# One decoder layer on one core: the start-up order, the second half's SiLU, and the order of the last additions

## The chip, the core and the metric

The kernel runs on one core of one Trainium2 chip. The core has five engines with an instruction queue each, which run in parallel and meet at semaphores only: TensorE (PE; its weight loads are listed as PEld), VectorE (DVE), ScalarE (ACT), GpSimd (POOL), and SyncE (SP), which only issues DMAs here. Every engine takes its own instructions strictly in the order in which they were written. The metric is device microseconds of one execution.

## The reference, cut to what matters

```python
x = _layernorm(x + attn(x, weight_qkv, weight_proj))   # 4 batches of 256 tokens, 256 wide
x = _layernorm(x + mamba(ctx_1024, x, ...))             # z = x: the gate
x = _layernorm(x + ffn(x, W_up, W_down, W_gate, W_expert))

# attn: 16 heads of 128 in 4 key/value groups, causal softmax, projection back to 256
# mamba: 256 channels, 16 states
u  = silu(conv4(in_proj_w @ hidden) + conv_b)
dt_low, Bm, Cm = split(x_proj_w @ u)
dt = softplus(dt_proj_w @ dt_low + dt_proj_b)
state = state * exp(dt * A) + (dt * u) * Bm             # a scan over the 256 tokens
y  = (state . Cm + D * u) * silu(z)
# ffn: relu(x @ W_up) @ W_down + sum(softmax(top 2)) * (x @ W_expert)
```

## The kernel before, in words

The work is an order written out by hand for every engine. Its unit is the step `s` = 0 to 16. Step `s` belongs to attention group `i = s` (batch `i // 4`, key/value group `i % 4`, four heads), whose scores, row maxima and exponentials are made there, while group `j = s - 1` gets its transposes, its product with V and its projection, and group `s + 1` its Q, K and V.

TensorE's step: `scores_top` and two `scores_bottom` (L435 to L448), then `transposes(j, 0)` (L460), the three units of `qkv_unit(s + 1, n)` into the one bank `w_ps` (L371 to L373; each waits until ACT has copied the last one out), between them `project(j - 1, 1)` (L486), the other transposes and `pv` (L472), then `project(j, 0)`. `scores_top(i)` waits for the copy of group `i`'s K and V (`kv_copy`, L756) and for all eight exponentials of group `i - 1` (L767, L772), as both share the score banks.

DVE: `row_max` (L1050), `invert_sums` (the reciprocal of the softmax sums, L1054), then the scan. The scan is cut into 32 tiles of 128 x 1024, eight for each batch (two states, two channel halves, 256 tokens). A tile is `drive_in` (dt*u*B, L1074), `scan` (L1082) and `times_c` (L1091). `scan_tiles(s)` tells which tiles a step has: one in step 1, two in most others. ACT makes each tile's decay (`scan_decay`, four exponentials, L802). POOL scales the group's exponentials by the reciprocal sums (`scale_rows`, eight instructions, L1442); TensorE's transposes wait for it. POOL also issues the DMAs that sum the tiles into `y_sb` in memory (`accumulate`, L1431), one after the other, and one per batch that adds `D*u` (L1427), ahead of the tile `SKIP_AT[b] + 1`. `skip(c)` multiplies `u` by D in place first. `gate(b)` (L1115; for batch 0 with `fold_first`, L1113) reads the finished `y_sb`.

Ahead of step 0 stand TensorE's input projection and ACT's and DVE's four-tap convolution, for two token halves `c` = 0, 1 (two channel halves `j` each). `conv_silu(c)` makes `u` with ACT's Silu, whose table is another than the one with the exponential and the logarithm (`preload_act_table_set`, L914). `x_proj(c)` and `dt_proj(j, c)` on TensorE (L498, L506), `dt_copy`, `soft_exp`, `soft_log` on ACT and `series`, `softplus`, `dt_u` on DVE make dt for a half. `x_low` (L1480) splits the tokens of batches 1 to 3 into a high and a low float16 part, `wq_low` (L1031) the weights.

After step 16 comes the last batch's end. TensorE projects the last group in two token halves (`last_project(a)`, L666). DVE's `add_last(a)` (L1325) adds half `a`, takes its moments and subtracts the mean; POOL's `last_factor` raises the variance to the power -0.5; ACT's Silu (L1001) makes the gate. `fold_last` (L1105, L1108) waits for the last summing DMA and finishes `y`; `gate_last(a)` (L1336) multiplies. TensorE transposes the product (L695), DVE adds it to the residual (L1355). `idle_products(n)` (L672) are `n` products of which nothing is used, in `WARM = (4, 2)`: four behind the gated transposes, two ahead of `up`.

Of the kernel before, what the change touches and what calls it, by code (L numbers as in the profile page):

```python
# [13 lines left out]
P = 128  # L14
# [30 lines left out]
FIRST_TILES = ([], [0], [1, 2], [3, 4], [5, 6], [7, 8], [9, 10], [11, 12], [13, 14, 15])  # L45
# [10 lines left out]
def decay_tiles(s, place):  # L56

    tiles = scan_tiles(s)
    if s == 1:
        return {"middle": [0], "end": [1]}.get(place, [])  # L60
# [14 lines left out]
WARM = (4, 2)  # L75
# [14 lines left out]
SKIP_AT = (4, 4, 4, 1)  # L90
# [31 lines left out]
def decoder_kernel(nc, xT, x, wqkvT, wpT, ctxT, inT, conv_w, conv_b, xprojT, dtT, dt_b, A_log, D_skip,  # L122
                   upT, downT, gateT, expert, out):
    bc_rows = nc.dram_tensor("bc_rows", (2, B, NS * S), F32, kind="Internal").ap()
    with ExitStack() as ctx:
# [30 lines left out]
        cb = sb("cb", [P, DT])  # L156
        xp_w = sb("xp_w", [P, DT, DTR + 2 * NS])
# [85 lines left out]
        in_done, tap_done, conv_done, u_done = sem("in_done"), sem("tap_done"), sem("conv_done"), sem("u_done")  # L243
        xp_done, xdbl_done, dtp_done, dt_out = sem("xp_done"), sem("xdbl_done"), sem("dtp_done"), sem("dt_out")
# [3 lines left out]
        skip_done, zero_done = sem("skip_done"), sem("zero_done")  # L248

# [44 lines left out]
        def _(sp):  # L294
# [51 lines left out]
            sp.wait_ge(xdbl_done, 2)  # L346
            store_rows(1)
# [18 lines left out]
        def _(pe):  # L366
# [124 lines left out]
            def x_proj(c):  # L491
                pe.wait_ge(u_done, 2 * c + 2)
# [100 lines left out]
            for s in range(NG):  # L593
# [6 lines left out]
                if s == 0:  # L600
                    x_proj(0)
                if j >= 0:
# [31 lines left out]
                if s == 2:  # L634
                    dt_proj(1, 1)
# [56 lines left out]
            for j in range(2):  # L692
                pe.wait_ge(last_gated, j + 1)
# [5 lines left out]
            idle_products(WARM[0])  # L699
# [5 lines left out]
            idle_products(WARM[1])  # L705
# [28 lines left out]
        def _(act):  # L734
# [23 lines left out]
            def conv_silu(c):  # L758
                for j in range(DT):
                    act.wait_ge(conv_done, 3 * (2 * c + j + 1))  # L760
                    act.activation(u[:, j, half(c)], conv[:, j, half(c)], ACT.Silu, bias=cb[:, j:j + 1]).then_inc(u_done, 1)
# [147 lines left out]
            conv_silu(0)  # L909
            xdbl_copy(0)  # L910
            q_copy(1, 0)
            conv_silu(1)
            q_copy(1, 1)
            act.preload_act_table_set("natural_log_exp_and_others")  # L914
            act.activation(a_mat[:], a_mat[:], ACT.Exp).then_inc(a_exp, 1)

            for s in range(NG):
# [40 lines left out]
                if s == 1:  # L958
                    xdbl_copy(1)
# [580 lines left out]
```

## Time and profile before

| | us |
|---|---|
| median of 3 runs | 302.99 (302.7 to 304.75) |
| the profiled execution | 306.21 |
| its span, first to last instruction | 304.4 |

| engine | busy us | share of the span |
|---|---|---|
| PE | 283.1 | 93% |
| PEld | 242.2 | 80% |
| DVE | 258.8 | 85% |
| ACT | 223.0 | 73% |
| POOL | 154.5 | 51% |

The shares are means over the whole span. With PE at 93% what counts is where PE stands still or runs at the lower clock, and which engine sets the pace between.

### The profile page before, as it was taken

Reading aid. Unit: us, or ns where it says so; the run is one execution under the profiler, and the core shown is the slowest. Engines: PE = TensorE matmul, PEld = TensorE weight load, DVE = VectorE, ACT = ScalarE, POOL = GpSimd, SP = SyncE. Lnnn points to the kernel's source line nnn. Section 1 sums busy time; section 2 is a strip of 40 time slices with the busy share of each in tenths; the row PEclk is TensorE's granted clock in tenths of the full one; section 3 lists DMA queues with packets and bytes.
Section 4 is the critical chain, followed back from the end, with each engine's and each line's share of the span. In section 5 each row is a group of like instructions: output and inputs, shape, how many; then the busy total and the mean of one; then the engine's idle time right before and its main releaser. Section 6 shows DMA issues by size and latency. Waiting matters only on the chain. (4 is left out here: it accounts for less than half of the span.)

```text
span 304.4 us, 5414 instructions
## 1 busy us (share of the span) xinstructions
PE 283.1 (93%) x1872; PEld 242.2 (80%) x1872; DVE 258.8 (85%) x328; ACT 223.0 (73%) x640; POOL 154.5 (51%) x184
## 2 busy tenths in 40 slices
PE   3996899999998999999999999999999999899693
PEld 2753768879897897899888988898888988698463
DVE  0298499969999999995998999995989999996756
ACT  2348989687887689697778689797877897957224
POOL 2391609891934982937246754665493714422100
PEclk9999799999999999999999999999999999999869
DMA  7998400197474736564668635856757265538002
GB/s 226 330 363 250 180 0 11 57 253 185 95 187 82 192 70 165 106 173 104 161 151 198 148 106 131 203 107 149 173 139 203 38 152 124 109 71 167 7 0 69
DMA packets 18955, 42.89 MB, mean 141 GB/s; under 512 B 3305, under 2 KB 9969, under 8 KB 18929
## 3 DMA queue, kind: packets, MB, share of 16 engines
q0 software_dynamic: 5264, 15.73, 28.3%
q1 hardware_dynamic: 13664, 26.82, 27.2%
q8 instruction: 15, 0.25, 0.3%
q14 instruction: 12, 0.09, 0.1%
HBM read 25.64 MB, written 1.18 MB: 88 GB/s over the span
## 5 line engine op out<-in xcount | busy, mean ns | idle before, releaser
L1442 POOL TENSOR_SCALAR e_sb<-e_sb,rsum 128x128 f32<-128x128 f32 x120 | 102.8, 1123 | 16.9 <-DVE rsum L1054 16.9
L1082 DVE TENSOR_TENSOR_SCAN wqkv_f<-decay,wqkv_f 128x1024 f32<-128x1024 f32 x32 | 75.6, 2362 | 1.4 <-ACT decay L802 0.4
L1431 POOL DMA_DIRECT2D y_sb<-wqkv_f x27 | 23.5, 869 | 75.4 <-DMA y_sb<-wqkv_f 41.3
L486 PE MATMUL proj_ps<-wp_f,o_sb 128*128 128x256 f32 x240 | 57.0, 380 | 0.0
L802 ACT ACTIVATE decay<-dt,a_mat 128x255 f32<-128x255 f32 x128 | 54.0, 498 | 0.8 <-DVE dt L1243 0.8
L486 PEld LDWEIGHTS proj_ps<-wp_f,o_sb 128*128 128x128 f32 x240 | 43.3, 190 | 5.5 <-issue 0.8
L1050 DVE TENSOR_REDUCE negmax<-s_ps 128x2 f32<-128x512 f32 (+1 forms) x48 | 31.4, 681 | 15.0 <-PE s_ps L438 13.9
L371 PE MATMUL w_ps<-xT_hi,wqkv_hi 128*128 128x256 f16 x150 | 41.0, 273 | 1.6 <-ACT q_sb L750 1.6
L1074 DVE TENSOR_TENSOR wqkv_f<-du,b_row 128x1024 f32<-128x1024 f32 x32 | 42.3, 1322 | 0.0
L373 PE MATMUL w_ps<-xT_hi,wqkv_lo 128*128 128x256 f16 x150 | 40.9, 273 | 0.0
L372 PE MATMUL w_ps<-xT_lo,wqkv_hi 128*128 128x256 f16 x150 | 40.9, 273 | 0.0
L1091 DVE TENSOR_TENSOR wqkv_f<-wqkv_f,c_row 128x1024 f32<-128x1024 f32 x28 | 36.0, 1286 | 0.9
L472 PE MATMUL o_ps<-pt_sb,kv_sb 128*128 128x256 f32 x120 | 36.1, 382 | 0.0
L781 ACT ACTIVATE pt_sb<-pt_ps 128x384 f32<-128x384 f32 x60 | 29.5, 492 | 5.7 <-PE pt_ps L460 5.6
L787 ACT ACTIVATE o_sb<-o_ps 128x512 f32<-128x512 f32 x30 | 17.9, 595 | 20.2 <-PE o_ps L473 20.0
L448 PE MATMUL s_ps<-kv_sb,q_sb 128*128 128x256 f32 x128 | 32.5, 384 | 0.0
L460 PE MATMUL pt_ps<-ident,e_sb 128*128 128x128 f32 x180 | 29.7, 274 | 2.9 <-ACT pt_sb L781 1.5
L772 ACT ACTIVATE e_sb<-s_ps,negmax 128x256 f32<-128x256 f32 x64 | 30.4, 498 | 0.3 <-DVE negmax L1050 0.3
L460 PEld LDWEIGHTS pt_ps<-ident,e_sb 128*128 128x128 f32 x180 | 21.6, 141 | 6.8 <-POOL e_sb L1442 1.8
L750 ACT ACTIVATE q_sb<-w_ps 128x512 f32<-128x512 f32 x30 | 18.1, 603 | 11.7 <-PE w_ps L373 11.7
L448 PEld LDWEIGHTS s_ps<-kv_sb,q_sb 128*128 128x128 f32 x128 | 22.2, 194 | 3.9
L473 PEld LDWEIGHTS o_ps<-pt_sb,kv_sb 128*128 128x128 f32 x120 | 22.8, 190 | 3.1
(219 smaller groups left out, 542.3 us busy)
## 6 DMA issues: line engine op xcount, KB each, us to landing
y_sb<-wqkv_f POOLq DMA_DIRECT2D x27, 512.0 KB, 5.1
b_row<-bc_rows SPq DMA_DIRECT2D x16, 512.0 KB, 4.5
c_row<-bc_rows SPq DMA_DIRECT2D x16, 512.0 KB, 4.4
wp_f<-in_wpT SPq DMA_DIRECT2D x1, 2048.0 KB, 12.8
wqkv_f<-in_wqkvT SPq DMA_DIRECT2D x1, 1536.0 KB, 7.5
resid<-in_x SPq DMA_DIRECT2D x1, 1024.0 KB, 5.1
y_sb<-u POOLq DMA_DIRECT2D x4, 256.0 KB, 4.1
wqkv_f<-in_wqkvT SPq DMA_DIRECT2D x1, 768.0 KB, 8.1
```

The costliest lines, as they stand in the source:

```text
L371: pe.matmul(o, lh, rh, start=k == 0, stop=False)
L372: pe.matmul(o, lh, rl, start=False, stop=False)
L373: m = pe.matmul(o, ll, rh, start=False, stop=k == n - 1)
L448: m = pe.matmul(o[:, n, :], q_sb[:, q0:q0 + P], kv_sb[:, i % 3, 0:S], start=False, stop=True, skip_group_check=True)
L460: m = pe.transpose(pt_ps[:, n * P:(n + 1) * P], e_sb[:, i % 2, h, n * P:(n + 1) * P], ident[:])
L472: pe.matmul(o, kv_sb[:, i % 3, S:S + D], p_t[:, 0:S], start=True, stop=False, skip_group_check=True)
L486: m = pe.matmul(proj_ps[:, a * HID:(a + 1) * HID], o_sb[:, h, a * P:(a + 1) * P], wp_f[:, g * QPG + h, :], start=g == h == a == 0, stop=g ...
L802: e = act.activation(decay[:, t % RING, at + 1:at + S], dt[:, j, b * S + 1:(b + 1) * S], ACT.Exp, scale=a_mat[:, j, 2 * m + n:2 * m + n + 1])
L1074: dve.tensor_tensor(four(drive[:, t % 2, :]), du[:, :, tokens(b)].unsqueeze(1).broadcast_to((P, 2, DT, S)), rows.unsqueeze(2).broadcast_to ...
L1082: dve.tensor_tensor_scan(h_st[:, t % RING, :], decay[:, t % RING, :], drive[:, t % 2, :], 0.0, ALU.mult, ALU.add).then_inc(scan_done, 1)
L1091: dve.tensor_tensor(h if m else y_sb[:, b % 2, :, :, :], h, rows.unsqueeze(2).broadcast_to((P, 2, DT, S)), ALU.mult).then_inc(hc_done, 1)
L1442: pool.tensor_scalar(e, e, rsum[:, i % 2, 2 * h + n:2 * h + n + 1], 1.0, ALU.mult, ALU.mult).then_inc(e_scaled, 1)
```

## The change

It has two parts that don't touch each other.

**The start.** On DVE the maxima of group 0 come ahead of the second half's convolution taps. On ACT the second half's `conv_silu` is gone: the table with exponential and logarithm is loaded behind the first half's Silu, and the second half's Silu is made later of exponential, logarithm and exponential (`conv_exp` and `conv_log` in step 1, `conv_sigmoid` in step 2) and of a multiplication on DVE (`conv_out`, two instructions, in step 2). `neg_cb` is the negated bias for it. `kv_copy(1)` moves behind the exponentials of group 0. Tile 0 of the scan moves from step 1 to step 2. `x_proj(1)` moves from step 1 to step 2 and `dt_proj(j, 1)` from step 2 to step 3, with their copies. `x_low` moves from POOL in step 1 to DVE in step 1, with a third of `wq_low`. `skip` of the first half moves from POOL in step 2 to ACT in step 4, and batch 0's `D*u` is added ahead of tile 7 instead of tile 5. SP loads the FFN weights ahead of storing the second half's B and C.

**The end.** `routing_weights` and `add_last(1)` come ahead of `fold_last`, and `WARM` is (3, 8, 2): three idle products between the two pairs of gated transposes, eight behind them.

```diff
-FIRST_TILES = ([], [0], [1, 2], [3, 4], [5, 6], ...
+FIRST_TILES = ([], [], [0, 1, 2], [3, 4], [5, 6], ...
-WARM = (4, 2)
+WARM = (3, 8, 2)
+SKIP_STEP = 4
-SKIP_AT = (4, 4, 4, 1)
+SKIP_AT = (6, 4, 4, 1)
...
             def x_proj(c):
-                pe.wait_ge(u_done, 2 * c + 2)
+                pe.wait_ge(u_mul if c else u_done, DT)
...
             for j in range(2):
+                if j:
+                    idle_products(WARM[0])
                 pe.wait_ge(last_gated, j + 1)
...
-            idle_products(WARM[0])
+            idle_products(WARM[1])
...
+            def conv_exp():
+                for j in range(DT):
+                    act.wait_ge(conv_done, 3 * (DT + j + 1))
+                    act.activation(sp_e[1][:, j, :], conv[:, j, half(1)], ACT.Exp, scale=-1.0,
+                                   bias=neg_cb[:, j:j + 1]).then_inc(conv_sig, 1)
+
+            def conv_log():
+                act.wait_ge(conv_sig, 2)
+                act.activation(sp_e[1], sp_e[1], ACT.Ln, bias=1.0).then_inc(conv_sig, 1)
+
+            def conv_sigmoid():
+                act.wait_ge(conv_sig, 3)
+                act.activation(sp_e[1], sp_e[1], ACT.Exp, scale=-1.0).then_inc(conv_sig, 1)
...
+            def x_low():
+                dve.wait_ge(x_rest_hi, 1)
+                for kk in range(KT):
+                    dve.tensor_tensor(xT_lo[:, kk, S:], xT_f[:, kk, S:], xT_hi[:, kk, S:], ALU.subtract).then_inc(x_rest_lo, 1)
+
+            def conv_out():
+                dve.wait_ge(neg_cb_done, 1)
+                dve.wait_ge(conv_sig, 4)
+                for j in range(DT):
+                    dve.scalar_tensor_tensor(out=u[:, j, half(1)], in0=conv[:, j, half(1)], scalar=cb[:, j:j + 1],
+                                             in1=sp_e[1][:, j, :], op0=ALU.add, op1=ALU.mult).then_inc(u_mul, 1)
...
             add_last(0)
-            fold_last()
             routing_weights(LB - 1)
             add_last(1)
+            fold_last()
             gate_last(0)
```

ACT from the second half's first tap to the end of step 0. Before, the second half's Silu stands between the copies of group 1's queries, and the exponentials (`e_sb,esum`) behind all of them:

```order
L761 ACTIVATE u<-dt,cb 128x512 x2
L808 ACTIVATE xdbl<-t_ps 40x512
L750 ACTIVATE q_sb<-w_ps 128x512
L761 ACTIVATE u<-dt,cb 128x512 x2
L750 ACTIVATE q_sb<-w_ps 128x512
L914 ACT_TABLE_LOAD
L915 ACTIVATE a_mat<-a_mat 128x32
L767 ACTIVATE e_sb,esum<-s_ps,negmax 128x128 x4
L756 ACTIVATE kv_sb<-w_ps 128x512
L772 ACTIVATE e_sb,esum<-s_ps,negmax 128x256 x4
L813 ACTIVATE sp<-pt_ps,dtb 128x512
```

And in the changed kernel:

```order
L772 ACTIVATE u<-dt,cb 128x512 x2
L941 ACT_TABLE_LOAD
L792 ACTIVATE e_sb,esum<-s_ps,negmax 128x128 x4
L833 ACTIVATE xdbl<-t_ps 40x512
L761 ACTIVATE q_sb<-w_ps 128x512
L797 ACTIVATE e_sb,esum<-s_ps,negmax 128x256 x4
L761 ACTIVATE q_sb<-w_ps 128x512
L838 ACTIVATE sp<-pt_ps,dtb 128x512
L839 ACTIVATE du<-pt_ps,dtb 128x512
L767 ACTIVATE kv_sb<-w_ps 128x512
```

The table load and the exponentials moved ahead of both query copies, and the K and V copy (`kv_sb`) to behind two of the four activations for dt.

DVE in steps 1 and 2, before, from the addition that finishes dt to step 2's second tile:

```order
L1243 TENSOR_TENSOR dt<-dt,du 128x2x512
L1247 TENSOR_TENSOR du<-dt,u 128x2x512
L1054 RECIPROCAL rsum<-esum 128x8
L1074 TENSOR_TENSOR wqkv_f<-du,b_row 128x1024
L1082 SCALAR_TENSOR_TENSOR wqkv_f<-decay,wqkv_f 128x1024
L1091 TENSOR_TENSOR y_sb<-wqkv_f,c_row 128x1024
L1050 TENSOR_REDUCE negmax<-s_ps 128x4
L1074 TENSOR_TENSOR wqkv_f<-du,b_row 128x1024
L1050 TENSOR_REDUCE negmax<-s_ps 128x2 x2
```

And in the changed kernel:

```order
L1298 TENSOR_TENSOR dt<-dt,du 128x2x512
L1097 RECIPROCAL rsum<-esum 128x8
L1302 TENSOR_TENSOR du<-dt,u 128x2x512
L1265 TENSOR_TENSOR xT_lo<-xT_f,xT_hi 128x768 x2
L1074 SCALAR_TENSOR_TENSOR wqkv_lo<-wqkv_f,wqkv_hi 128x2x768
L1093 TENSOR_REDUCE negmax<-s_ps 128x4
L1117 TENSOR_TENSOR wqkv_f<-du,b_row 128x1024
L1093 TENSOR_REDUCE negmax<-s_ps 128x2 x2
L1125 SCALAR_TENSOR_TENSOR wqkv_f<-decay,wqkv_f 128x1024
L1134 TENSOR_TENSOR y_sb<-wqkv_f,c_row 128x1024
L1097 RECIPROCAL rsum<-esum 128x8
L1271 SCALAR_TENSOR_TENSOR u<-dt,cb,sp 128x512 x2
```

Tile 0 (the row that writes `y_sb`) went behind step 2's maxima (`negmax`), with `conv_out` (the row that writes `u`) behind it; the two splits stand where the tile was.

## Rows read from the trace of the kernel before

**Rows 1.** Windows: stretch, length, PE, PEld, DVE, ACT, POOL busy, PEclk, DMA, GB/s.

```profile
66.66:113.44 46.78, 45.30 (x325) 40.14 (x324) 46.17 (x44) 37.49 (x110) 30.18 (x34) 1.00 0.58 141
123.41:284.90 161.49, 159.75 (x1099) 142.88 (x1099) 145.50 (x189) 124.34 (x370) 81.70 (x98) 1.00 0.59 135
```

**Rows 2.** Timeline of PE, steps 1 and 2: start, us, instructions, idle before.

```profile
31.52 0.58 PE L435 MATMUL s_ps<-mask_b,ident_b 128*128 128x512 bf16 x1 [3.54 <-ACT e_sb L772]
...
36.10 0.49 PE L460 MATMUL pt_ps<-ident,e_sb 128*128 128x128 f32 x3
...
42.01 1.91 PE L498 MATMUL t_ps<-u,xp_w 128*40 128x512 f32 x4
...
48.55 0.38 PE L435 MATMUL s_ps<-mask_b,ident_b 128*128 128x512 bf16 x1
...
51.61 0.49 PE L460 MATMUL pt_ps<-ident,e_sb 128*128 128x128 f32 x3
```

**Rows 3.** Windows, as rows 1, at the start of step 1's scores.

```profile
32.00:34.00 2.00, 2.00 (x11) 1.94 (x10) 0.15 (x1) 1.97 (x4) 2.00 (x6) 0.50 0.88 358
```

**Rows 4.** Timeline of ACT: the copy of group 1's K and V.

```profile
28.95 0.60 ACT L756 ACTIVATE kv_sb<-w_ps 128x512 f32<-128x512 f32 x1
```

**Rows 5.** Timeline of DVE, steps 1 to 3.

```profile
36.30 0.69 DVE L1050 TENSOR_REDUCE negmax<-s_ps 128x2 f32<-128x512 f32 x1 [0.28 <-PE s_ps L448]
...
44.69 1.23 DVE L1074 TENSOR_TENSOR wqkv_f<-du,b_row 128x1024 f32<-128x1024 f32 x1
46.02 2.29 DVE L1082 TENSOR_TENSOR_SCAN wqkv_f<-decay,wqkv_f 128x1024 f32<-128x1024 f32 x1
...
52.89 3.78 DVE L1082 TENSOR_TENSOR_SCAN wqkv_f<-decay,wqkv_f 128x1024 f32<-128x1024 f32 x1
56.71 2.48 DVE L1091 TENSOR_TENSOR wqkv_f<-wqkv_f,c_row 128x1024 f32<-128x1024 f32 x1
...
66.66 0.69 DVE L1050 TENSOR_REDUCE negmax<-s_ps 128x4 f32<-128x512 f32 x1 [2.47 <-PE s_ps L438]
```

**Rows 6.** Timeline of POOL, step 1: scaling of group 1 and `x_low`.

```profile
44.93 7.98 POOL L1442 TENSOR_SCALAR e_sb<-e_sb,rsum 128x128 f32<-128x128 f32 x8 [8.56 <-DVE rsum L1054]
52.88 5.23 POOL L1480 TENSOR_TENSOR xT_lo<-xT_f,xT_hi 128x768 f16<-128x768 f32 x2
```

**Rows 7.** Timeline of DVE: step 5's reciprocal, and step 6's fold.

```profile
103.27 0.19 DVE L1054 RECIPROCAL rsum<-esum 128x8 f32<-128x8 f32 x1
...
121.02 0.68 DVE L1113 TENSOR_TENSOR y_sb<-y_sb 128x512 f32<-128x512 f32 x1
```

**Rows 8.** The page's DMA issues: count, size, median us to landing.

```profile
y_sb<-wqkv_f POOLq DMA_DIRECT2D x27, 512.0 KB, 5.1
...
y_sb<-u POOLq DMA_DIRECT2D x4, 256.0 KB, 4.1
```

**Rows 9.** Timeline of DVE at the end.

```profile
282.38 0.69 DVE L1105 TENSOR_TENSOR y_sb<-y_sb 128x512 f32<-128x512 f32 x1 [3.22 <-DMA y_sb<-wqkv_f]
...
284.45 0.42 DVE L1325 TENSOR_TENSOR resid<-w_ps,resid 128x256 f32<-128x256 f32 x1
...
288.31 0.48 DVE L1355 SCALAR_TENSOR_TENSOR sp<-resid,rstd,s_ps 128x256 f32<-128x256 f32 x1 [0.57 <-PE s_ps L695]
```

**Rows 10.** Timeline of PE at the end.

```profile
279.46 1.98 PE L666 MATMUL w_ps<-wp_f,e_sb 128*128 128x256 f32 x8
...
283.01 1.89 PE L564 MATMUL s_ps<-xT_f,sp 128*128 128x256 f32 x8
...
288.28 1.91 PE L672 MATMUL w_ps<-wqkv_hi 128*128 128x512 f16 x4
...
292.92 1.64 PE L712 MATMUL s_ps<-sp,xT_f 128*128 128x128 f32 x8
294.39 1.06 PE L712 MATMUL w_ps<-sp,xT_f 128*128 128x128 f32 x8
```

**Rows 11.** Windows, as rows 1, around the last batch's second residual.

```profile
288.00:293.50 5.50, 4.80 (x15) 2.46 (x15) 3.98 (x11) 1.97 (x6) 0.00 (x0) 0.50 0.00 0
```

More of the change, by code:

```diff
@@ L59, in decay_tiles @@
     if s == 1:
-        return {"middle": [0], "end": [1]}.get(place, [])
+        return [0] if place == "end" else []
+    if s == 2:
+        return {"top": [1], "middle": [2, 3]}.get(place, [])
     if place == "top":
@@ L601, in _ @@
                     x_proj(0)
+                if s == 3:
+                    dt_proj(0, 1)
                 if j >= 0:
@@ L612, in _ @@
                     pv(j, 0)
+                if s == 3:
+                    dt_proj(1, 1)
                 if more:
@@ L626, in _ @@
                     qkv_unit(s + 1, 2)
+                if s == 2:
+                    x_proj(1)
                 if j >= 0:
@@ L756, in kv_copy, with conv_silu @@
                 act.activation(kv_sb[:, i % 3, :], w_ps, ACT.Copy, scale=KV_OUT).then_inc(w_free, 1)
[L758 removed]
+            def conv_silu():
                 for j in range(DT):
[L760 to L761 removed]
+                    act.wait_ge(conv_done, 3 * (j + 1))
+                    act.activation(u[:, j, half(0)], conv[:, j, half(0)], ACT.Silu, bias=cb[:, j:j + 1]).then_inc(u_done, 1)
+            def conv_exp():
[9 more added lines that the diff above has]
+                act.activation(sp_e[1], sp_e[1], ACT.Exp, scale=-1.0).then_inc(conv_sig, 1)
             def top_exp(i, h):
@@ L822, in soft_log, with skip @@
                 act.activation(dt[:, :, half(c)], sp_e[c], ACT.Ln, bias=1.0).then_inc(sp_ln, 1)
+            def skip():
+                act.wait_ge(du_done, 1)
+                for j in range(DT):
+                    act.activation(u[:, j, half(0)], u[:, j, half(0)], ACT.Copy, scale=d_col[:, j:j + 1]).then_inc(skip_done, 1)
             def norm_factor(n, b):
@@ L933, in _ @@
                     bottom_exp(i, 1)
-                if more and s:
+                if more and s > 1:
                     q_copy(s + 1, 0)
+                if s == 1:
+                    pt_copy(0, 1)
+                    soft_log(0)
+                    q_copy(2, 1)
                 if i < NG:
@@ L938, in _ @@
                     bottom_exp(i, 3)
-                if j >= 0:
+                if j >= 1:
                     pt_copy(j, 1)
+                if s == 2:
+                    conv_sigmoid()
+                if s == 3:
+                    dt_copy(1, 1)
                 phases(tail_at(ACT_TAIL, s, "0"))
-                if more and s:
+                if more and s > 1:
                     q_copy(s + 1, 1)
                 if s == 0:
+                    q_copy(1, 1)
                     dt_copy(0, 0)
+                    kv_copy(1)
                     dt_copy(1, 0)
+                    act.activation(a_mat[:], a_mat[:], ACT.Exp).then_inc(a_exp, 1)
                 if j >= 0:
                     pt_copy(j, 2)
+                if s == 1:
+                    act.wait_ge(neg_cb_done, 1)
+                    conv_exp()
                 if j >= 0:
@@ L968, in _ @@
                 if s == 2:
-                    dt_copy(1, 1)
+                    xdbl_copy(1)
                 if s == 3:
                     soft_log(1)
+                if s == SKIP_STEP:
+                    skip()
                 for t in decay_tiles(s, "end"):
@@ L1275, in _ @@
                     softplus(0)
+                    invert_sums(1)
                     dt_u(0)
@@ L1282, in _ @@
                     times_c(t0)
-                if i < NG - 1:
+                if 1 < i < NG - 1:
                     invert_sums(i)
                 phases(tail_at(DVE_TAIL, s, "a"))
+                if s == 2:
+                    conv_out()
                 if s == 4:
@@ L1293, in _ @@
                 if s == 1:
-                    drive_in(t0)
-                    scan(t0)
-                    times_c(t0)
+                    x_low()
+                    wq_low(LOW_ORDER[2])
+                    dve.wait_ge(wq_lo_done, len(LOW_ORDER))
+                    dve.wait_ge(wq1_lo_done, KT)
                 for t in rest:
@@ L1497, in _ @@
                 if s == 6:
-                    skip(1)
+                    skip()
                 if s == 9:
                     fold_halves(1)
-                if s == 1:
-                    x_low()
-                if s == 2:
-                    skip(0)
                 for t in scan_tiles(s)[1:]:
```

70 lines of the change are left out of this document (32 added, 38 removed).

## The prediction

> **What bounds the kernel now.** I read the windows by step first, then each engine's idle time, then the timelines of the start and the end. TensorE is the bound from step 6 on: from the first gated transposes to the last expert product it is busy 159.75 of 161.49 us at full clock [rows 1]. Between, in steps 3 to 5, DVE sets the pace: 46.17 of 46.78 us busy, while TensorE stands 1.5 us [rows 1]. So time can be won where TensorE waits ahead of step 1, in DVE's work of steps 1 to 5, and behind the last projection. A microsecond won on TensorE at the start reaches the end only as far as DVE, which follows through steps 2 to 5, is early by as much.
>
> At the start TensorE waits 3.54 us for group 0's last exponential before step 1's scores [rows 2]. While it waits its clock falls: in the next 2 us the granted clock is 0.50, the 1.2 GHz level [rows 3], and the scores take 36.10 - 31.52 = 4.58 us where step 2's take 51.61 - 48.55 = 3.06 [rows 2]. At the end DVE idles 3.22 us in front of the fold, until the last summing DMA has landed, and only behind the fold adds the second half of the last projection, whose moments, power, Silu and gate all follow; the second residual begins at 288.31, 3.86 us after that addition [rows 9].
>
> **The start, on TensorE.** What TensorE had to do ahead of step 1 ends at 31.52 - 3.54 = 27.98. Step 1's scores need two things more: group 0's exponentials and group 1's K and V copy. The exponentials now follow right behind the table load, without the second Silu and two query copies ahead of the first four. The copy, 0.60 us [rows 4], needs TensorE's last product, so it can end at 28.6. That one is now the later of the two: 31.52 - 28.6 = 2.9 us. With less than 1 us of standing still I take the clock to stay up, and the scores to cost 3.06: another 1.5. Step 1's scores then end at 31.65 instead of 36.10, 4.45 us early.
>
> The rest of step 1 on TensorE was 48.55 - 36.10 = 12.45 us. `x_proj(1)` leaves it (1.91) [rows 2]. What is added on ACT: the two exponentials of the convolution stand ahead of the copy that frees `o_ps`. Two activations on 512 columns like the copy of rows 4 are 1.2 us, and I put them on the path whole; their bound from below is nothing, if ACT is ahead. 12.45 - 1.9 + 1.2 = 11.75, and step 2's scores start at 43.4 instead of 48.55: 5.15 us early.
>
> **The start, on DVE.** Step 1: the third maximum ended at 37.0 and tile 0 began at 44.69 [rows 5], 7.7 us of softplus and `dt_u`, which stay. With the scores ended at 31.65 the maximum ends at 32.4, this work at 40.1. Behind it come `x_low` (two of 768 columns, at 1.23 us for 1024 [rows 5] 0.92 each) and a third of `wq_low` (1536 columns, 1.85): 3.7, so 43.8. Step 2's first scores, a third of the 3.06 us, are out at 44.5, so both are hidden by DVE's wait for them; should step 1 on TensorE be faster still, they are next.
>
> Step 2: from TensorE's 48.55 to the end of DVE's step 2 at 66.66 - 2.47 = 64.19 [rows 2, 5] DVE took 15.64 us. Added: tile 0 (1.23 + 2.29 + 1.23 = 4.75) [rows 5] and `conv_out` (two of 512 columns, half of 1.23 each: 1.25). Removed: step 2's scan of tile 1 took 3.78 instead of 2.29 and its product with C 2.48 instead of about 1.23 while POOL ran `x_low` from 52.88 for 5.23 us [rows 5, 6]; with `x_low` gone from POOL I take off 1.49 + 1.25. The sum is 15.64 + 4.75 + 1.25 - 2.74 = 18.9, and DVE ends step 2 at 43.4 + 18.9 = 62.3. Step 3's maxima began at 66.66 after 2.47 us of waiting for TensorE; TensorE would now have them 5.15 us earlier, at 61.5, so DVE is the late one and starts at 62.3: **4.3 us early**.
>
> Steps 3 to 5 hold the same tiles as before, at DVE's pace [rows 1], so the 4.3 us arrive at step 6. `x_proj(1)` waits in step 2 for `conv_out`, with TensorE's whole queue behind it; TensorE is ahead of DVE by then, which covers about 1 us. `dt_proj` is moved with it and costs TensorE the same in step 3. `skip` on ACT (two activations, 1.2 us) lies in step 4, where DVE paces. SP's weights go earlier and no row load waits for the second half's store before step 5: nothing.
>
> **The late `D*u`.** Moved ahead of tile 7, it makes POOL's step 5 a chain: scaling eight blocks (7.98) [rows 6], then the DMA of `u` (4.1), then tile 7's sum (5.1) [rows 8]: 17.2 us from step 5's reciprocal, before at 103.27, now at 99.0. It ends at 116.2. `fold_first` came at 121.02 [rows 7], now at 116.7. So it fits by 0.5 us, and is the first thing to be late. From step 6 TensorE is dense and nothing of its work changes, so 4.3 us is my value for the start. Bounds: nothing, if the fold is late by all of it, and 7 us, if TensorE's 5.15 us carry through and the 1.5 us that it stands in steps 3 to 5 go too.
>
> **The end.** The second half of the last projection ends on TensorE at 279.46 + 1.98 = 281.4 [rows 10] (all times of the end as before, to be shifted by 4.3). `add_last(1)` with its moments is four instructions, the first 0.42 [rows 9] and none longer, about 1.4 us, of which 1 us lies in the wait for the DMA at 282.38; the fold starts at 282.9 and takes about 1.4 (two additions of 0.69) [rows 9], to 284.3. Meanwhile POOL and ACT make the second gate. Behind the fold stand the first gating (0.42), the shared expert's addition (0.69) and the second gating (0.42): 285.9. TensorE is free at 283.01 + 1.89 = 284.9 [rows 10], so its first transposes start there, the three idle products fit, and the second transposes end near 286.4. The second residual begins at 286.45 instead of 288.31: **1.85 us**.
>
> The clock: from 288.0 to 293.5 it was 0.50 [rows 11], after TensorE had waited twice for the gates. Then four idle products took 1.91 [rows 10], 0.48 each, and the first `up` 294.39 - 292.92 = 1.47 us against 1.06 for the equal second one at the risen clock [rows 10]. With 3 + 8 + 2 products in the gaps TensorE stands still for under 1 us at a time, and I take the clock to hold: 0.4 us on the `up`, 0.5 on the two idle products ahead of it (0.24 each saved), and about 0.3 on four transposes, at 0.18 each by the `up`'s eight: **1.2 us**. The Trainium skill, "TensorE: Matmul & The Clock Gate", section "What's actually happening", has the low clock as the default and activity as what lifts it. By that rule the idle products are what holds the clock, in line with rows 3 and 11, both behind standing still; were they too little, the 1.2 us would be gone and the sum end at 296.9.
>
> **Sum.** 4.3 + 1.85 + 1.2 = 7.3 us. The profiled execution took 306.2, 1.8 more than its span of 304.4, and comes to 298.9. It lies 3.2 above the median; taken off that, 303.0 - 7.3 = **295.7 us**.
>
> **Rivals.** *The start is swallowed (0.24).* The fold waits for tile 7's sum, or `x_proj(1)` for `conv_out`, and 1 to 2 us of 4.3 are left. For it: 0.5 and 1 us of slack. Against: the DMA chain need not take POOL's 8 us whole. About 298.5.
>
> *The first exponentials don't get ahead (0.06).* They are moved, but ACT is held by the chain of copies and activations between, and step 1 begins as late as before; against it, the order leaves two short copies ahead of the last four. The end alone: 303.0 - 3.05 = 299.9.
>
> *The clock falls at the end all the same (0.08).* The eight products at 0.48 are 1.9 us more than four were, beside the lost 1.2; part of it fits in the wait for the normalized rows. 297 to 298.8.
>
> *TensorE paces instead of DVE (0.09).* Then 7 us at the start: 293.
>
> *POOL and DVE get in each other's way (0.05), on the other side.* Step 2 now has three tiles beside POOL's scaling. If every tile's scan and both its products are slowed as at 52.89 and 56.71 (1.5 + 2 x 1.25), that is 4 us a tile, 12 in all, 7.7 more than the start wins; less 3.05 at the end, 307.6. It decides from 7.3 us of added DVE time. Against it: tile 0 ran beside the scaling of group 1 at 1.23 and 2.29 [rows 5, 6], and POOL was the one that was slow. The Trainium skill, "SBUF — State Buffer", section "Who interferes with whom", has a DVE instruction with two SBUF inputs and a GpSimd read shut each other out, the first to start winning. By it either engine may lose, and moving `x_low` to DVE would not end the conflict.
>
> **Numbers.** The forecast has 0.48. The bounds of 8 in 10 reach from the case where TensorE paces (293, less 0.5 for a cheaper end) to the middle between the swallowed start and the end alone: 292.5 to 299.4. A measurement of this kernel tells about 1%, 3 us, from no change: faster than 300.0 are the forecast and all rivals but the last, and half of the second, 0.92; 0.05 of it goes to same, for losses of several cases at once. Faster 0.87, same 0.08, slower 0.05.
>
> **What would show it.** Right: step 1's scores start near 28.6 at full clock; step 2's scores near 43.4; scan and product of step 2 at 2.3 and 1.2 us; step 3's maxima near 62.3; step 6's fold without a wait for a DMA; the last gate ahead of the fold's end, and clock 1.00 through the second residual. Wrong: DVE waiting in `fold_first` for `y_sb`, TensorE idle at `x_proj(1)`, or DVE's tiles of step 2 over 5 us each.

## The result, and the profile after

| | before | after |
|---|---|---|
| median | 305.61 us (302.7 to 308.33, 20 runs) | 302.08 us (300.94 to 306.45, 20 runs) |
| the profiled execution | 306.21 us, span 304.4 | 300.94 us, span 299.0 |

The ratio of after to before is 0.9905, with a 95% interval of 0.9879 to 0.9932; it leaves disturbed executions out, so it isn't the quotient of the medians. The change wins 0.95%, 2.9 us of 305.6. The prediction had 7.3 us and a range that ended at 299.4: it was wrong, in its size. Its base, the median of three runs, was 302.99 us, and the median of twenty is 305.61: 2.6 of the 6.4 us by which 295.7 missed 302.08 are that base, 3.8 are the terms.

The two profiled executions differ by 5.3 us, but 1.1 us of that is not the change's: step 0's scores begin at 16.55 in the trace before and at 15.43 in the one after, and in ten more traces of either start they begin anywhere between 14.94 and 16.79, as the inputs land. So below, times of the start are counted from step 0's scores of their own trace.

The windows of the changed kernel, for the same stretches as [rows 1, 3, 11] (columns as there):

```profile
62.56:107.81 45.25, 44.34 (x315) 38.39 (x315) 44.26 (x44) 39.48 (x113) 27.94 (x33) 1.00 0.58 142
119.80:282.47 162.67, 159.97 (x1099) 142.85 (x1099) 148.63 (x194) 124.22 (x369) 85.38 (x102) 1.00 0.60 135
28.00:30.00 2.00, 2.00 (x16) 1.77 (x15) 0.86 (x2) 2.00 (x7) 2.00 (x6) 1.00 1.03 258
284.00:289.50 5.50, 4.46 (x27) 2.64 (x26) 3.79 (x11) 1.67 (x6) 0.00 (x0) 1.00 0.00 0
```

The last two are the clock terms: 1.00, the 2.4 GHz level, where [rows 3] and [rows 11] had 0.50. From the first gated transposes to the last expert product TensorE took 162.67 us, 1.18 more than before.

TensorE in steps 1 and 2 (timeline), against [rows 2]:

```profile
27.54 0.39 PE L444 MATMUL s_ps<-mask_b,ident_b 128*128 128x512 bf16 x1 [0.69 <-ACT kv_sb L767]
...
30.61 0.49 PE L469 MATMUL pt_ps<-ident,e_sb 128*128 128x128 f32 x3
...
38.91 0.67 PE L481 MATMUL o_ps<-pt_sb,kv_sb 128*128 128x256 f32 x2 [1.19 <-ACT o_sb L812]
...
42.02 0.38 PE L444 MATMUL s_ps<-mask_b,ident_b 128*128 128x512 bf16 x1
```

The wait of 3.54 us is down to 0.69, and it is the K and V copy that ends last, as forecast; the scores take 30.61 - 27.54 = 3.07 us. The two exponentials of the convolution cost the 1.2 us that they were put at (1.19 in front of L481). Step 2's scores begin 42.02 - 15.43 = 26.59 us after step 0's; the forecast was 43.4 - 16.55 = 26.85.

DVE, steps 1 to 3, against [rows 5]:

```profile
31.42 1.47 DVE L1278 TENSOR_SCALAR sp<-sp 128x1024 f32<-128x1024 f32 x1
32.92 2.53 DVE L1281 TENSOR_TENSOR sp<-sp 128x1024 f32<-128x1024 f32 x1
35.49 1.22 DVE L1284 SCALAR_TENSOR_TENSOR sp<-sp 128x1024 f32<-128x1024 f32 x1
36.63 0.69 DVE L1289 TENSOR_SCALAR sp<-sp 128x1024 f32<-128x1024 f32 x1
...
44.76 0.69 DVE L1093 TENSOR_REDUCE negmax<-s_ps 128x4 f32<-128x512 f32 x1
...
54.21 2.38 DVE L1125 TENSOR_TENSOR_SCAN wqkv_f<-decay,wqkv_f 128x1024 f32<-128x1024 f32 x1
56.62 1.23 DVE L1134 TENSOR_TENSOR wqkv_f<-wqkv_f,c_row 128x1024 f32<-128x1024 f32 x1
...
62.56 0.68 DVE L1093 TENSOR_REDUCE negmax<-s_ps 128x4 f32<-128x512 f32 x1
```

Scan and product of step 2 are at 2.38 and 1.23 us, where [rows 5] had 3.78 and 2.48: that step held. But in step 1 two operations of softplus (`sp`, the first two rows) take 1.47 and 2.53 us, where the same two took 0.68 and 1.23 before. POOL's rows (timeline) show what ran beside them:

```profile
30.88 1.47 POOL L1476 TENSOR_SCALAR wqkv_hi<-wqkv_f 128x1536 f16<-128x1536 f32 x1
...
32.92 1.47 POOL L1534 TENSOR_SCALAR xT_hi<-xT_f 128x1536 f16<-128x1536 f32 x1
```

DVE's second operation started together with POOL's second split and is longer by 1.31 us, most of that split's 1.47. The Trainium skill, "SBUF — State Buffer", section "Who interferes with whom", says that VectorE and GpSimd share a pair of ports, that the engine that issues first holds it for its whole instruction and that the other is blocked; this pair of rows agrees with it, though both begin at 32.92 and don't tell which was first. Step 2's maxima come at 44.76 without any wait: DVE's own work, longer by what the two operations grew, is now what they stand behind.

Around step 6's fold, DVE, then TensorE, then POOL, against [rows 7]:

```profile
99.75 0.20 DVE L1097 RECIPROCAL rsum<-esum 128x8 f32<-128x8 f32 x1
...
117.68 0.69 DVE L1156 TENSOR_TENSOR y_sb<-y_sb 128x512 f32<-128x512 f32 x1 [2.19 <-DMA y_sb<-wqkv_f]
```

```profile
119.80 0.66 PE L526 MATMUL t_ps<-ident,sp 128*128 128x128 f32 x4 [2.48 <-DVE sp L1170]
```

```profile
96.33 0.92 POOL L1490 DMA_DIRECT2D y_sb<-wqkv_f  x1
100.06 8.18 POOL L1501 TENSOR_SCALAR e_sb<-e_sb,rsum 128x128 f32<-128x128 f32 x8 [2.80 <-DVE rsum L1097]
108.19 1.21 POOL L1486 DMA_DIRECT2D y_sb<-u  x1
112.56 0.89 POOL L1490 DMA_DIRECT2D y_sb<-wqkv_f  x1 [3.16 <-DMA y_sb<-u]
```

DVE reaches the fold at 117.68 - 2.19 = 115.49 and waits for the sum that POOL issued at 112.56. That one waited for the transfer of `u`, and this for POOL to come through its eight scaling blocks. TensorE's 2.48 us are the same wait passed on.

The end: DVE, then TensorE, against [rows 9, 10].

```profile
279.12 0.42 DVE L1384 TENSOR_TENSOR resid<-w_ps,resid 128x256 f32<-128x256 f32 x1 [1.71 <-PE w_ps L675]
...
280.53 0.69 DVE L1148 TENSOR_TENSOR y_sb<-y_sb 128x512 f32<-128x512 f32 x1
...
283.90 0.48 DVE L1414 SCALAR_TENSOR_TENSOR sp<-resid,rstd,s_ps 128x256 f32<-128x256 f32 x1 [0.42 <-PE s_ps L706]
```

```profile
277.04 1.98 PE L675 MATMUL w_ps<-wp_f,e_sb 128*128 128x256 f32 x8
...
283.81 1.89 PE L681 MATMUL w_ps<-wqkv_hi 128*128 128x512 f16 x8
...
289.01 1.06 PE L723 MATMUL w_ps<-sp,xT_f 128*128 128x128 f32 x8
```

From the last projection's second half to the second residual it is 283.90 - 277.04 = 6.86 us; before, 288.31 - 279.46 = 8.85. The order gives 1.99 (forecast 1.85). From that residual to the second `up` it is 289.01 - 283.90 = 5.11 against 294.39 - 288.31 = 6.08: the clock gives 0.97 (forecast 1.2). The eight idle products cost 0.24 each.

### The profile page after: what moved, and what is told of

Read it like the earlier page. It is cut to its first block and busy times, and to the rows that moved or that the text cites. A ratio compares the mean times of both kernels' runs of the same rounds, so it can differ in the third digit from the quotient of the medians.

```text
span 299.0 us, 5433 instructions
## 1 busy us (share of the span) xinstructions
PE 280.2 (94%) x1879; PEld 239.3 (80%) x1879; DVE 261.0 (87%) x332; ACT 225.9 (76%) x645; POOL 159.0 (53%) x180
## 3 DMA queue, kind: packets, MB, share of 16 engines
q0 software_dynamic: 5264, 15.73, 29.0%
HBM read 25.64 MB, written 1.18 MB: 90 GB/s over the span
## 5 line engine op out<-in xcount | busy, mean ns | idle before, releaser
L1501 POOL TENSOR_SCALAR e_sb<-e_sb,rsum 128x128 f32<-128x128 f32 x120 | 114.4, 1120 | 19.6 <-DVE rsum L1097 19.6
L1125 DVE TENSOR_TENSOR_SCAN wqkv_f<-decay,wqkv_f 128x1024 f32<-128x1024 f32 x32 | 74.8, 2339 | 1.3 <-ACT decay L827 0.2
L1117 DVE TENSOR_TENSOR wqkv_f<-du,b_row 128x1024 f32<-128x1024 f32 x32 | 41.6, 1300 | 0.0
L481 PE MATMUL o_ps<-pt_sb,kv_sb 128*128 128x256 f32 x120 | 36.1, 383 | 1.2 <-ACT o_sb L812 1.2
L1134 DVE TENSOR_TENSOR wqkv_f<-wqkv_f,c_row 128x1024 f32<-128x1024 f32 x28 | 34.9, 1245 | 0.9
L812 ACT ACTIVATE o_sb<-o_ps 128x512 f32<-128x512 f32 x30 | 17.9, 597 | 20.6 <-PE o_ps L482 20.5
L792 ACT ACTIVATE e_sb<-s_ps,negmax 128x128 f32<-128x128 f32 x64 | 22.4, 361 | 5.1 <-DVE negmax L1093 5.1
```

The source lines that it names most:

```text
L481: pe.matmul(o, kv_sb[:, i % 3, S:S + D], p_t[:, 0:S], start=True, stop=False, skip_group_check=True)
L1117: dve.tensor_tensor(four(drive[:, t % 2, :]), du[:, :, tokens(b)].unsqueeze(1).broadcast_to((P, 2, DT, S)), rows.unsqueeze(2).broadcast_to ...
L1125: dve.tensor_tensor_scan(h_st[:, t % RING, :], decay[:, t % RING, :], drive[:, t % 2, :], 0.0, ALU.mult, ALU.add).then_inc(scan_done, 1)
L1134: dve.tensor_tensor(h if m else y_sb[:, b % 2, :, :, :], h, rows.unsqueeze(2).broadcast_to((P, 2, DT, S)), ALU.mult).then_inc(hc_done, 1)
L1501: pool.tensor_scalar(e, e, rsum[:, i % 2, 2 * h + n:2 * h + n + 1], 1.0, ALU.mult, ALU.mult).then_inc(e_scaled, 1)
```

## The experiments

The times are medians, the ratios against runs of the kernel before on the same chip (medians 306.12, 306.12 and 306.54 us in the three groups, experiments 1 to 4, 5 to 8, 9 and 10). The table sets beside them where steps 2, 6, 7 and 15 begin on TensorE, each counted from step 0's scores of its own trace (start of the mask's product of that step minus that of step 0).

| kernel | median us | ratio (95%) | s2 | s6 | s7 | s15 |
|---|---|---|---|---|---|---|
| before, as profiled | | | 32.00 | 93.95 | 110.39 | 240.00 |
| after, as profiled | 302.08 | 0.9905 (0.9879, 0.9932) | 26.59 | 90.13 | 107.90 | 238.27 |
| 1 end alone | 302.85 | 0.9892 (0.984, 0.9944) | 31.45 | 93.28 | 108.64 | 238.89 |
| 2 start alone | 305.95 | 0.9973 (0.9923, 1.0023) | 26.59 | 90.13 | 107.88 | 238.03 |
| 3 `u` ahead of tile 6 | 303.33 | 0.9891 (0.9835, 0.9948) | 26.59 | 90.08 | 106.47 | 236.80 |
| 4 split early | 304.88 | 0.9974 (0.994, 1.0008) | 26.58 | 89.75 | 111.50 | 241.14 |
| 5 no `u` in batch 0 | 298.24 | 0.9734 (0.9699, 0.9769) | 26.59 | 90.16 | 105.91 | 235.39 |
| 6 `u` between the blocks | 299.67 | 0.979 (0.9746, 0.9833) | 26.59 | 90.11 | 105.70 | 235.38 |
| 7 order alone | 304.38 | 0.9929 (0.9892, 0.9965) | 33.37 | 95.03 | 110.88 | 241.10 |
| 8 idle products alone | 304.69 | 0.9968 (0.9936, 0.9999) | 33.06 | 94.72 | 109.83 | 240.08 |
| 9 end, and 6's issue | 302.77 | 0.9865 (0.9795, 0.9935) | 33.33 | 93.62 | 109.98 | 240.33 |
| 10 both 4 and 6 | 301.72 | 0.9878 (0.9827, 0.993) | 26.59 | 89.80 | 106.42 | 236.63 |

**1 and 2: which half of the change gives the time.** The kernel before with the new end:

```diff
-WARM = (4, 2)
+WARM = (3, 8, 2)
...
             add_last(0)
-            fold_last()
             routing_weights(LB - 1)
             add_last(1)
+            fold_last()
```

> The old start with the new end. If the end won what the forecast gave it (1.85 us by the order, 1.2 us by the clock), this is 3 us faster than the kernel before, ratio 0.990, and the whole measured gain is the end's. If the two parts share the gain as the profiled pair shows them (about 1.7 at the start, 3 at the end), the ratio is 0.990 too, but the start alone then shows 0.994. If the end's gain came only with the start's, the ratio is 1.00.

And the changed kernel with the old end:

```diff
-WARM = (3, 8, 2)
+WARM = (0, 4, 2)
...
             add_last(0)
+            fold_last()
             routing_weights(LB - 1)
             add_last(1)
-            fold_last()
```

> The new start with the old end. Theory A (the fold of batch 0 waits 2.2 us for its late sum, which takes the start's gain back): 1.5 to 2 us faster than before, ratio 0.994. The forecast's start: 4.3 us, 0.986. If the start gives nothing at all: 1.00.

The end alone gives 1.08%, 3.3 us, as expected, and the start alone 0.27%, with an interval that holds zero and also theory A's 0.994. In the table the new start (after, and 2) is 4.9 to 6.8 us ahead of the five old ones (before, 1, 7, 8, 9) at step 2, 3.2 to 4.9 at step 6, and at step 7 only 0.7 to 3.0. So the lead is made; 1.6 to 3.3 us of it go between steps 2 and 6, and another 1.3 to 2.7 in step 6, where the fold waits.

**3: the transfer of `u` one tile earlier.**

```diff
-SKIP_STEP = 4
+SKIP_STEP = 3
-SKIP_AT = (6, 4, 4, 1)
+SKIP_AT = (5, 4, 4, 1)
```

> The changed kernel with the product D*u added ahead of tile 6 instead of tile 7, and made a step earlier on ACT; nothing else. Theory A: the sum of tile 7 lands about 4 us earlier, the fold of batch 0 no longer waits, and the 2.2 us come back: ratio to before near 0.983, 2 us under the changed kernel. Theory B (DVE, slowed in step 1 by POOL's splits, sets the start's gain, and the fold's wait hides nothing else): at most 0.5 us under the changed kernel, 0.989.

Its ratio does not tell it from the changed kernel, and lies where theory B had it. Its trace does tell it: step 7 begins 1.43 us earlier, and the fold waits 0.68 us instead of 2.19. It is a part of the cure, since now POOL waits for the transfer ahead of the scaling, which starts 85.73 us after step 0's scores instead of 84.63 (102.10 - 16.37, 100.06 - 15.43) and takes 9.65 us instead of 8.18.

**4: POOL's last weight split ahead of group 0's scaling,** to free DVE's step 1.

```diff
                 if g == 0:
-                    scale_rows(0)
                     pool.wait_ge(q01_loaded, 16)
                     pool.wait_ge(wq_loaded[0], 16)
                 wq_high(g)
+            scale_rows(0)
```

> The changed kernel with the split of the last third of the weights on POOL ahead of the scaling of group 0, in POOL's idle time, where it stood before the change. Theory B: softplus on DVE in step 1 is slowed by one POOL instruction less, 0.8 to 1.3 us, step 3's maxima come as much earlier and so does the end. Theory A: the maxima of step 3 come earlier, but the fold still waits about 2 us; since the sum of tile 7 hangs on step 5's reciprocal it moves along, so up to 1 us at the end as well. If POOL's splits do not slow DVE, nothing moves.

The second of the two operations went back from 2.53 to 1.22 us (the first took 1.65, beside the other split), and DVE reached the fold at 120.13 - 5.67 = 114.46 in its trace, 98.73 us after step 0's scores and 1.33 earlier than in the changed kernel. The time rose all the same, which neither theory had, for the sums came later, not earlier. DVE at the fold, and POOL ahead of it:

```profile
120.13 0.69 DVE L1156 TENSOR_TENSOR y_sb<-y_sb 128x512 f32<-128x512 f32 x1 [5.67 <-DMA y_sb<-wqkv_f]
```

```profile
99.07 1.28 POOL L1490 DMA_DIRECT2D y_sb<-wqkv_f  x1
99.68 10.02 POOL L1501 TENSOR_SCALAR e_sb<-e_sb,rsum 128x128 f32<-128x128 f32 x8
108.90 1.98 POOL L1486 DMA_DIRECT2D y_sb<-u  x1
113.82 0.89 POOL L1490 DMA_DIRECT2D y_sb<-wqkv_f  x1 [2.94 <-DMA y_sb<-u]
```

The last sum frees the fold 104.40 us after step 0's scores instead of 102.25. Of these 2.15 us, 0.41 lie in the issue of `u`, which stands behind eight blocks that take 10.02 us here; 0.55 lie between it and the issue of tile 7's sum, and 1.19 between that and the fold. The two transfers took 4.6 and 6.2 us to land instead of 4.1 and 5.0; why, no run shows. So the earlier DVE did not bring the chain forward, and the slower blocks are the smaller part of its delay. TensorE stood for 5.12 us in front of the gated transposes, and its clock was then 0.50 from 122 to 124 us, so the 111.50 of the table holds a loss of clock too.

**5: the chain without the transfer of `u`.** The sum D*u of batch 0 is left out.

```diff
-                if m == SKIP_AT[b] + 1:
+                if m == SKIP_AT[b] + 1 and b:
...
-    return SUMS * (b + 1) - 1 if b >= 0 else 0
+    return SUMS * (b + 1) - 2 if b >= 0 else 0
...
-    return sums_of(b - 1) + m + (1 if m > SKIP_AT[b] else 0)
+    return sums_of(b - 1) + m + (1 if b and m > SKIP_AT[b] else 0)
```

> The changed kernel without the transfer that adds D*u to batch 0 (the sum for batch 0 is left out, so its output differs there). In the changed kernel DVE waits 2.19 us in the first fold for tile 7's sum, and step 7's scores begin 107.90 us after step 0's. Theory A, the chain of summing transfers is all that eats the start's gain: with one transfer less (4.2 us) the fold waits for nothing, step 7's scores begin 105.7 us after step 0's, and the time is 2.2 us less than the changed kernel's, a ratio to the kernel before of 0.983. Theory B, the start was not won further on either: another wait takes over (the 0.44 us in front of the transposes of the normalized rows in step 7 grows to 2 us or more), step 8 begins as late as before, ratio 0.990.

**6: nothing left out, `u` issued between the fourth and the fifth block.**

```diff
-                if m == SKIP_AT[b] + 1:
+                if m == SKIP_AT[b] + 1 and b:
...
                         pool.tensor_scalar(e, e, rsum[:, i % 2, 2 * h + n:2 * h + n + 1], 1.0, ALU.mult,
                                            ALU.mult).then_inc(e_scaled, 1)
+                    if i == 5 and h == 1:
+                        pool.wait_ge(skip_done, DT)
+                        pool.wait_ge(acc_done, 16 * sums_upto(SKIP_AT[0]))
+                        pool.dma_start(y_sb[:, 0, 0, :, :], u[:, :, tokens(0)], accum_op=ALU.add).then_inc(acc_done, 16)
```

> The changed kernel with nothing left out; POOL issues the transfer of batch 0's D*u between the fourth and the fifth of step 5's eight scaling blocks, instead of behind the eighth. Tile 6's sum landed at about 101.4 in the changed kernel and the fourth block ends near 104, so POOL should not wait there. Theory A: the transfer ends 4 us earlier, tile 7's sum near 114, the fold (DVE is there at 115.5) waits for nothing, ratio 0.983 as without the transfer. Theory B: ratio 0.990. A third way: the transfer's wait or its issue (1.2 us on POOL) holds the other four blocks, and TensorE's transposes of step 6 wait for them by 1 to 2 us: ratio 0.988 to 0.990, with that wait in the trace.

They take 8.1 and 6.4 us off the kernel before, and step 7 begins 105.91 and 105.70 us after step 0, as expected of the first (105.7). Both ratios are under the expected 0.983; the interval of 6 just reaches it, that of 5 does not, and its trace, which from step 0 to the end is 2.9 us shorter than the changed kernel's, does not account for all of its ratio. Experiment 6 computes everything and has the lowest ratio of all that do. POOL in step 5, then DVE at the fold:

```profile
99.47 1.62 POOL L1501 TENSOR_SCALAR e_sb<-e_sb,rsum 128x128 f32<-128x128 f32 x4 [2.88 <-DVE rsum L1097]
101.42 1.23 POOL L1506 DMA_DIRECT2D y_sb<-u  x1 [0.33 <-issue]
102.23 5.64 POOL L1501 TENSOR_SCALAR e_sb<-e_sb,rsum 128x128 f32<-128x128 f32 x4
107.82 0.86 POOL L1490 DMA_DIRECT2D y_sb<-wqkv_f  x1
```

```profile
114.72 0.69 DVE L1156 TENSOR_TENSOR y_sb<-y_sb 128x512 f32<-128x512 f32 x1
```

The transfer goes out at 101.42 instead of behind the eighth block, tile 7's sum follows at 107.82, and the fold waits for nothing. Step 8 begins 15.73 us after step 7 instead of 16.39: TensorE's wait of 0.44 us for batch 0's normalized rows, there in the changed kernel, is gone too.

**7 and 8: the two terms of the end by themselves.** 7 is experiment 1 with `WARM = (0, 4, 2)`, 8 is experiment 1 with `fold_last()` back in its old place.

> The kernel before with the new order of the last additions alone; the idle products as before (none between the gated transposes, four behind them, two ahead of the up product). My theory: order and clock are two terms that add. The second gate comes 1.85 to 2.0 us earlier; the clock falls as before or not, as TensorE's wait for the gates is now short: ratio 0.9935 (clock falls) to 0.990 (clock holds). Rival: the order gives all that the end gave, the idle products are not needed: 0.989, with a clock of 1.00 between the first gate and the up product.

> The kernel before with the idle products (3, 8, 2) alone, the last additions in the old order. My theory: the clock holds from the first gate on, the four behind become eight at half the price, 1.2 us are won, ratio 0.996. Rival: TensorE's wait of 1.5 us for the first gate remains, so the clock falls all the same, and four more idle products at 0.48 us each on the path cost up to 1.9 us: ratio 1.000 to 1.006.

They give 0.71% and 0.32%, 2.2 and 1.0 us, each within about 1 us, together 3.2 of experiment 1's 3.3. For the two stretches of the end, to the second residual and from there to the second `up`, the trace of 7 has 6.86 and 6.10 us, so the order gives its 1.99 without the clock; that of 8 has 8.38 and 5.11. The windows of 7, then of 8:

```profile
288.00:290.00 2.00, 0.38 (x3) 0.29 (x2) 1.59 (x7) 0.99 (x4) 0.00 (x0) 0.89 0.00 0
290.00:293.50 3.50, 3.48 (x17) 2.71 (x16) 1.52 (x4) 0.48 (x2) 0.00 (x0) 0.58 0.00 0
```

```profile
288.00:290.00 2.00, 1.24 (x6) 0.39 (x4) 1.63 (x6) 0.99 (x4) 0.00 (x0) 1.00 0.00 0
290.00:293.50 3.50, 3.22 (x26) 2.75 (x26) 1.62 (x5) 0.77 (x2) 0.00 (x0) 1.00 0.00 0
```

With four idle products the clock falls behind a wait of 1.62 us, though the gates are early; with the thirteen it holds, though TensorE waited 1.21 us for the first gate. The rivals, that the order alone would do, or that the clock would fall all the same, did not come true in these traces.

**9: experiment 6's issue with the old start.** Experiment 1 with experiment 6's edit and the changed kernel's `SKIP_AT`.

> The kernel before with the new end, and batch 0's D*u issued between the fourth and fifth scaling block of step 5, as in the run in which the changed kernel had it there; the start is the old one. It tells what that issue is worth without the new start. Theory A: with the old start DVE comes to the first fold 2 to 4 us later after step 0, when the chain of sums is about done (it waited 0.5 to 1.0 us in the runs with the old start), so the issue is worth at most 0.7 us here, and what the other run gained is the new start's: ratio 0.986 to 0.990. Rival: the issue itself is the gain and the new start is worth nothing: 0.979 as there.

0.9865 lies where theory A had it, though its interval just reaches 0.9795. Its trace begins step 7 109.98 us after step 0, 4.28 later than experiment 6, and step 15 4.95 later. Beside experiment 1's 0.9892 the issue by itself is worth nothing that the ratios can tell; it lets the start's gain through.

**10: the split early, with experiment 6's issue.**

> The changed kernel with batch 0's D*u issued between the fourth and fifth scaling block of step 5, and with POOL's last weight split ahead of group 0's scaling instead of behind it. The split slowed two of DVE's operations of step 1 in the changed kernel (1.47 and 2.53 us instead of 0.69 and 1.22); earlier, it slows them less, and DVE came to the fold 1.3 us earlier when this was done alone, but then waited 5.67 us for the sums and all was lost. Theory A, the sums' chain is what ate it: with the earlier transfer at least half of it is kept, ratio 0.974 to 0.978. Rival: the split early makes POOL's scaling later in every step, tile 6's sum has not landed in the middle of step 5's scaling, POOL stands there and the fold waits again: 0.985 or more, with that wait in the trace.

The rival's time came, 0.9878, and so did its late sum, though POOL had blocks to work on until then and did not stand still. POOL in step 5, the landing of the sum issued at 100.20 (tile 6's, from the DMA issues), then DVE at the fold:

```profile
100.20 1.28 POOL L1490 DMA_DIRECT2D y_sb<-wqkv_f  x1
100.81 7.41 POOL L1501 TENSOR_SCALAR e_sb<-e_sb,rsum 128x128 f32<-128x128 f32 x4
107.91 1.49 POOL L1506 DMA_DIRECT2D y_sb<-u  x1
108.73 2.69 POOL L1501 TENSOR_SCALAR e_sb<-e_sb,rsum 128x128 f32<-128x128 f32 x4
112.71 0.89 POOL L1490 DMA_DIRECT2D y_sb<-wqkv_f  x1 [1.28 <-DMA y_sb<-u]
```

```profile
y_sb<-wqkv_f POOLq DMA_DIRECT2D x1, 512.0 KB, 7.2
```

```profile
117.56 0.69 DVE L1156 TENSOR_TENSOR y_sb<-y_sb 128x512 f32<-128x512 f32 x1 [1.53 <-DMA y_sb<-wqkv_f]
```

The same first four blocks take 7.41 us here and 1.62 in experiment 6. There they ran beside DVE's additions from PSUM and its moments; here they start 1.3 us behind the reciprocal and meet the next tile's products and scan on 1024 columns of SBUF, which ran at their usual speed. POOL was the one that lost. But these blocks are not what held `u` back: it waits for tile 6's sum, which landed at 100.20 + 7.2 = 107.4, and went out at 107.91. That sum left 83.41 us after step 0's scores, behind step 4's eight blocks, which took 7.72 us; in experiment 6 they took 4.45, the sum left after 80.78 and landed in 5.1. DVE beside step 5's blocks, in experiment 6, then in 10:

```profile
99.28 0.64 DVE L1189 TENSOR_TENSOR resid<-proj_ps,resid 128x512 f32<-128x512 f32 x1
99.95 0.75 DVE L1175 BATCH_NORM_STATS2 stats<-resid 128x6 f32<-128x256 f32 x2
```

```profile
101.57 1.21 DVE L1117 TENSOR_TENSOR wqkv_f<-du,b_row 128x1024 f32<-128x1024 f32 x1
...
103.84 2.37 DVE L1125 TENSOR_TENSOR_SCAN wqkv_f<-decay,wqkv_f 128x1024 f32<-128x1024 f32 x1
```

## Why the prediction was wrong

- **TensorE's start (right).** Step 1's scores at full clock, the copy as the last wait, 1.2 us for the exponentials, step 2's scores at 26.59 for 26.85.
- **The clock in step 1 (right, but its size differs from execution to execution).** Experiment 1 has the old start and the same wait of 3.55 us, yet its scores take 33.49 - 30.44 = 3.05 us. In 7, 8 and 9 the clock fell to 0.50 as in [rows 3], and for longer: the scores take 5.93, 5.65 and 5.91 us. With the new start they take 3.06 or 3.07 in all seven traces. So the term is worth 0 to 2.9 us where I put 1.5. It is a part of the kernel's spread as well: of the 43 runs of the kernel before that the experiments' ratios go by, the five with a mean granted clock of 0.994 took 302.95 to 303.49 us, the 17 with 0.980 or less 305.43 to 307.50. The windows of experiment 1, then of 7:

```profile
32.00:34.00 2.00, 2.00 (x14) 1.66 (x13) 1.43 (x3) 1.97 (x6) 2.00 (x6) 1.00 0.39 158
```

```profile
32.00:34.00 2.00, 2.00 (x10) 1.84 (x9) 0.67 (x1) 1.97 (x4) 2.00 (x7) 0.50 0.58 238
```
- **DVE's steps 1 and 2 (wrong by 1.4 us).** "43.8 ... both are hidden by DVE's wait" failed. I looked for POOL's conflict in step 2, where it went, and not in step 1, where two splits now ran beside softplus: DVE came to step 2's maxima 44.76 - 15.43 = 29.33 us after step 0 instead of 43.8 - 16.55 = 27.25, the 2.1 us by which the two operations grew. DVE would have waited for the scores until 44.5 - 16.55 = 27.95, so 1.4 of them count. Step 3's maxima came at 47.13 instead of 45.75, 3.0 us earlier than before instead of 4.3.
- **Steps 3 to 5 (the sum met, the way to it not).** The 4.3 us did arrive at the fold: DVE was there 115.49 - 15.43 = 100.06 us after step 0, forecast 116.7 - 16.55 = 100.15. But step 5's reciprocal was only 2.4 us early (84.32 against 86.72). The other 2 us came behind it, from a product that is the same in both kernels. DVE in step 5, before, then after:

```profile
105.20 3.55 DVE L1074 TENSOR_TENSOR wqkv_f<-du,b_row 128x1024 f32<-128x1024 f32 x1
```

```profile
101.70 1.40 DVE L1117 TENSOR_TENSOR wqkv_f<-du,b_row 128x1024 f32<-128x1024 f32 x1
```

So the sum was right by luck: 2.1 us of it I hadn't seen. Nor are they the change's alone: with the old start in experiments 1, 7, 8 and 9 that product took 1.22 to 1.95 us, and DVE was at the fold 102.28 to 104.25 us after step 0 (before: 104.47). Against these the new start brings it there 2.2 to 4.2 us early.
- **The late `D*u` (the step that failed).** "So it fits by 0.5 us" rested on that reciprocal. It came 1.9 us later than I put it (84.32 for 99.0 - 16.55 = 82.45), and from it to the fold that waited for the chain's end it took 117.68 - 99.75 = 17.9 us for 17.2. 1.9 + 0.7 - 0.5 is 2.1 us past the slack, and the fold waited 2.19. So the term "4.3 us for the start" was cut to what the ratios can't tell from nothing. Experiments 5 and 6 agree with the rest of the working: with the chain out of the way step 15 begins 4.6 us earlier than in the trace before (3.5 to 5.7 earlier than in the five traces of the old start), and the ratio is 0.979 where 295.7 of 303.0 was 0.976.
- **The end (right).** 1.99 for 1.85 and 0.97 for 1.2 in the traces, 3.3 for 3.05 by experiment 1.
- **The rivals.** The swallowed start, at 298.5, was the right mechanism, and too small: I left it 1 to 2 us, where the ratio of experiment 2 shows 0.8 and that of the changed kernel, beside experiment 1, none. Its chance of 0.24 was too low for a slack of 0.5 us that was the difference of two chains. `x_proj(1)` did not wait, and the conflict of POOL and DVE is there, but not in step 2's tiles: it took 2.1 us on DVE in step 1, and otherwise its price on POOL.

The upper end of the range, the middle between 298.5 and 299.9, is 299.2 and not 299.4; nothing hangs on it.

What stays open: why a sum that the forecast put at the median of 5.1 us lands in 4.5 us at one place and in 6.2 to 7.9 at others (experiments 4, 5 and 10), which is the larger part of the chain's delay in experiment 4; and why POOL's blocks of step 4 are slower with the early split. In experiment 6 the last fold waits 0.72 us for its sum again, the next limit, which was not pursued.

## What to carry to other kernels

When a faster engine is to arrive earlier at a meeting point, work out every other chain that ends there from its own first event, and trust a slack only if it is larger than what those events may shift. Here POOL's DMA of `u` started when POOL's queue got there, 92.76 us after step 0's scores behind the eight blocks (changed kernel) and 86.48 between them (experiment 6): look for a place in the middle of a long block of work, as the issue of experiment 6 does. An engine that comes earlier can meet its neighbour at a worse place, as in experiments 4 and 10, so a local gain is only a gain if the chain it feeds is followed to where it is waited for.

## What the runs showed of the hardware

- Four equal scaling blocks on POOL took 1.62 us beside DVE's additions from PSUM and its moments, and 7.41 us beside DVE's products and scans in SBUF, which were not slowed (experiments 6 and 10).
- The other way round, a split of 1.47 us on POOL lengthened a product on DVE from 1.22 to 2.53 us when both began together (after, 32.92).
- After the same wait of 3.54 or 3.55 us TensorE's clock was 0.50 in four executions (before, 7, 8, 9) and 1.00 in one (1). Behind shorter waits it went either way too: it was 0.50 from 264 to 266 us behind a wait of 1.25 us in experiment 3, and 1.00 behind one of 1.21 us in experiment 8.
- In steps 4 to 6 a 512 KB sum that POOL issues took from 4.5 us (changed kernel, issued at 91.33) to 7.9 us (experiment 5, issued at 99.04) to land.
